# Second group's statistics behind the first convolution, and other slots for the side products of the first scan row

### What does this kernel compute?

```python
shift, scale, gate = jnp.split(silu(c) @ ada_w.T + ada_b, 3, axis=1)
xn = layernorm(x) * (1 + scale[:, None, :]) + shift[:, None, :]
x_in, z = jnp.split(xn @ in_proj_w.T, 2, axis=-1)          # 1024 channels each
u = silu(causal_conv(x_in, conv_w, taps=4) + conv_b)
dt_r, B, C = split(u @ x_proj_w.T)                          # 64, 16, 16
dt = softplus(dt_r @ dt_proj_w.T + dt_proj_b)
# per batch row, channel and each of 16 states n, over the 128 steps t:
h[n] = h[n] * exp(dt * A[n]) + dt * u * B[n]
y = sum_n(h[n] * C[n]) + u * D_param
x = x + gate[:, None, :] * ((y * silu(z)) @ out_proj_w.T)
# the attention layer follows, on this x
```

### What does the change do?

In the setup block the transposes of the second half of the first group's rows stand behind the last condition product and its transposes. The second group's rows get their statistics on VectorE behind the first convolution and are normalised behind the second; ScalarE makes their standard deviation at place 60 of row -2. The fourth convolution of the first group is made like the others, from a whole bank. XI 0 of the second group and Z 0 of the first go from the end of row -1 into row 0, where all side products up to XI 3 get other places and two of the bursts others. A number before the tuple's list is (block j, group offset); the list holds the places of the parts. VectorE's readout with C has one instruction for each state in both kernels.

```diff
--- before.py
+++ after.py
@@ -124,22 +124,29 @@
         ("XN", 1, 2, [35]),
         ("XP", 0, 1, [39, 41, 42, 44]),
         ("DT", 0, 1, [49]),
-        ("XI", 0, 2, [58, 58, 59, 59]),
-        ("Z", 0, 1, [60, 61, 62, 63]),
     ],
 }
 FRONT_CONV = {-2: [(51, 0), (60, 1)], -1: [(11, 2), (25, 3)]}
 FRONT_U = {-2: [(61, 0)], -1: [(11, 1), (25, 2), (36, 3)]}
 
 GATE_AT = [53, 54]
-B_FIRST_AT, XI_HALF_AT = 50, 22
+B_FIRST_AT = 50
 
 HEAD = [
-    ("XI", 1, 1, [0, 0, 0, 0]),
-    ("CV", 0, 1, [0, 0, 0, 0]),
+    ("XI", 0, 1, [0, 0, 1, 2]),
+    ("XI", 1, 1, [4, 4, 5, 5]),
+    ("CV", 0, 1, [6, 6, 6, 7]),
+    ("Z", 0, 0, [11, 11, 12, 12]),
 ]
-HEAD_SLOTS = {("Z", 1, 0): [9, 10, 11, 12], ("CV", 1, 1): [9, 10, 11, 12], ("CV", 2, 1): [15, 15, 16, 16]}
-HEAD_BURSTS = [(6, [("Z", 0, 0), ("CV", 0, 1)]), (14, [("Z", 1, 0), ("CV", 1, 1)])]
+HEAD_SLOTS = {
+    ("DT", 1, 0): [3],
+    ("XI", 2, 1): [9, 9, 10, 10],
+    ("Z", 1, 0): [13, 13, 14, 14],
+    ("CV", 1, 1): [15, 15, 15, 15],
+    ("CV", 2, 1): [17, 17, 17, 17],
+    ("XI", 3, 1): [23, 23, 24, 24],
+}
+HEAD_BURSTS = [(10, [("CV", 0, 1)]), (18, [("Z", 0, 0), ("Z", 1, 0), ("CV", 1, 1)])]
...
@@ -464,9 +469,8 @@
                 if part == 0:
                     wait(pe, xn_done, own * 2 + 2)
                 e = 2 * j + half
-                own_bank = own == 0 and j == 3 and half == 0
                 for k in two:
-                    last = pe.matmul(dA[:, 0, 0, :] if own_bank else out[:, half * GT:(half + 1) * GT], W["in"][:, k, e * P:(e + 1) * P],
+                    last = pe.matmul(out[:, half * GT:(half + 1) * GT], W["in"][:, k, e * P:(e + 1) * P],
                                      xnF[par][:, k, :], start=(k == 0), stop=(k == KD - 1))
             elif kind == "CV":
                 if part == 0:
...
@@ -591,9 +593,8 @@
                     last.then_inc(xn_done, 1)
             elif kind == "XI":
                 wait(act, filled["CV"], own * 4 + (j - 1))
-                e0 = 1 if own == 0 and j == 3 else 0
-                act.activation(xin[j % 2][:, e0:, :, TAPS - 1:].rearrange("p e b t -> p (e b) t"),
-                               src[:, e0 * GT:].rearrange("p (e b t) -> p (e b) t", b=GB, t=P), ACT.Copy).then_inc(xin_done, 1)
+                act.activation(xin[j % 2][:, :, :, TAPS - 1:].rearrange("p e b t -> p (e b) t"),
+                               src[:, :].rearrange("p (e b t) -> p (e b) t", e=2, b=GB), ACT.Copy).then_inc(xin_done, 1)
             elif kind == "O":
                 if last and j == 0:
                     act.wait_ge(st_done0, 2)
...
@@ -679,18 +680,18 @@
 
             def beside(q):
 
+                if at == FIRST and q == 60:
+                    act.wait_ge(st_done0, 1)
+                    act.activation(lnv[:, :], mv[:, :, 1], ACT.Ln, bias=C["eps"][:, 0:1]).then_inc(ln_done0, 1)
+                    act.wait_ge(ln_done0, 1)
+                    act.activation(rstd[:, :], lnv[:, :], ACT.Exp, scale=-0.5).then_inc(rstd_done0, 1)
                 for at_q, items in bursts_at(at):
                     for kind, j, d, bk in items:
                         if q == at_q:
                             soft(kind, j, bank[bk], g + d, (at + d) % 2)
-                if at == -1 and q == XI_HALF_AT:
-                    act.wait_ge(half_rows_then_b, 1)
-                    act.wait_ge(filled["CV"], 2)
-                    act.activation(xin[1][:, 0, :, TAPS - 1:], dA[:, 0, 0, :].rearrange("p (b t) -> p b t", b=GB),
-                                   ACT.Copy).then_inc(half_rows_then_b, 1)
                 if at == -1 and q == B_FIRST_AT + 3:
-                    act.wait_ge(half_rows_then_b, 3)
-                    act.activation(bc[:, 0, 0:2, :], dA[:, 2, :, :], ACT.Copy).then_inc(half_rows_then_b, 1)
+                    act.wait_ge(b_first, 1)
+                    act.activation(bc[:, 0, 0:2, :], dA[:, 2, :, :], ACT.Copy).then_inc(b_first, 1)
                 for at_q, j in FRONT_U.get(at, []):
                     if q == at_q:
                         soft("CV", j, front_conv[j % 2].rearrange("p e t -> p (e t)"), 0, 0)
...
@@ -729,11 +730,6 @@
                         act.activation(x_in[:, b, :], x_in[:, b, :], ACT.Identity, scale=rstd[:, b:b + 1],
                                        bias=nmr[:, b:b + 1]).then_inc(xhat_done, 1)
 
-            if at == FIRST:
-                act.wait_ge(st_done0, 1)
-                act.activation(lnv[:, :], mv[:, :, 1], ACT.Ln, bias=C["eps"][:, 0:1]).then_inc(ln_done0, 1)
-                act.wait_ge(ln_done0, 1)
-                act.activation(rstd[:, :], lnv[:, :], ACT.Exp, scale=-0.5).then_inc(rstd_done0, 1)
...
-        def second_rows():
+        def second_statistics():
 
             dve.wait_ge(x_loaded, 32)
             for b in range(GB):
@@ -792,44 +788,30 @@
             for b in range(GB):
                 last = dve.bn_aggr(mv[:, b, :], stats[:, b, :])
             last.then_inc(st_done0, 1)
+
+        def second_normalised():
+
             dve.wait_ge(rstd_done0, 1)
             for b in range(GB):
                 dve.tensor_scalar(x_second[:, b, :], x_second[:, b, :], mv[:, b, 0:1], rstd[:, b:b + 1], ALU.subtract,
                                   ALU.mult).then_inc(xhat_done, 1)
 
-        def tap(j, t, e, count):
-
-            acc = front_conv[j % 2][:, e, :].rearrange("p (b t) -> p b t", b=GB)
-            src, w = xin[j % 2][:, e, :, t:t + P], C["cw"][:, 2 * j + e, t:t + 1]
-            if t == 0:
-                last = dve.tensor_scalar(acc, src, w, None, ALU.mult)
-            else:
-
-                dve.wait_ge(tap_done, count)
-                last = dve.scalar_tensor_tensor(acc, src, w, acc, ALU.mult, ALU.add)
-            if t < TAPS - 1:
-                last.then_inc(tap_done, 1)
-            return last
-
         def first_conv(j):
 
             dve.wait_ge(xin_done, j + 1)
             wait(dve, u_done, j - 1)
             for t in range(TAPS):
                 for e in range(2):
-                    last = tap(j, t, e, j * 2 * (TAPS - 1) + 2 * (t - 1) + e + 1)
-            last.then_inc(filled["CV"], 1)
-
-        def last_conv(j):
-
-            wait(dve, u_done, j - 1)
-            for e in range(2):
-                if e == 0:
-                    dve.wait_ge(half_rows_then_b, 2)
-                else:
-                    dve.wait_ge(xin_done, j + 1)
-                for t in range(TAPS):
-                    last = tap(j, t, e, (2 * j + e) * (TAPS - 1) + t)
+                    acc = front_conv[j % 2][:, e, :].rearrange("p (b t) -> p b t", b=GB)
+                    src, w = xin[j % 2][:, e, :, t:t + P], C["cw"][:, 2 * j + e, t:t + 1]
+                    if t == 0:
+                        last = dve.tensor_scalar(acc, src, w, None, ALU.mult)
+                    else:
+
+                        dve.wait_ge(tap_done, j * 2 * (TAPS - 1) + 2 * (t - 1) + e + 1)
+                        last = dve.scalar_tensor_tensor(acc, src, w, acc, ALU.mult, ALU.add)
+                    if t < TAPS - 1:
+                        last.then_inc(tap_done, 1)
             last.then_inc(filled["CV"], 1)
 
...
@@ -885,10 +867,11 @@
                         gate_y(g - t // UNITS, j)
                 if at == FIRST and q == 0:
                     initial_values()
-                    second_rows()
                 for at_q, j in FRONT_CONV.get(at, []):
                     if q == at_q:
-                        (last_conv if j == 3 else first_conv)(j)
+                        first_conv(j)
+                        if at == FIRST:
+                            (second_statistics, second_normalised)[j]()
                 if at == -1 and q == UNITS - 1:
                     make_gate()
                 if at >= 0 and inside(at, 2) and q == Q_STATS:
...
@@ -1754,6 +1737,13 @@
 
     @block.tensor
     def _(pe):
+        def turn_rows(j):
+
+            for e in range(2):
+                for b in range(GB):
+                    k, o = 2 * j + e, (e * GB + b) * P
+                    last = pe.transpose(rows_turned[j][:, o:o + P], x[:, b, k * P:(k + 1) * P], C["ident"][:, :])
+            last.then_inc(edge["filled_XN"], 1)
 
         pe.wait_ge(silu_v, 1)
         pe.wait_ge(padded, 1)
@@ -1763,18 +1753,14 @@
                 last = pe.matmul(ps[TR * n:TR * (n + 1), 0:NW], cT[:, c, :], ada[:, c, n * NW:(n + 1) * NW], start=(c == 0), stop=(c == KC - 1))
             if c == KC - 1:
                 last.then_inc(mod_done, 1)
-            if KC - 3 <= c < KC - 1:
-                j = c - KC + 3
+            if c == KC - 3:
                 pe.wait_ge(bn_done, 2 * GB)
-                for e in range(2):
-                    for b in range(GB):
-                        k, o = 2 * j + e, (e * GB + b) * P
-                        last = pe.transpose(rows_turned[j][:, o:o + P], x[:, b, k * P:(k + 1) * P], C["ident"][:, :])
-                last.then_inc(edge["filled_XN"], 1)
+                turn_rows(0)
         pe.wait_ge(mod_copied, 1)
         for h in range(2):
```

(13 more changed lines are left out.)

### What did one profiled run look like?

How to read it: one execution, slowest core, us unless ns; L and a number is a source line. 1 busy time by engine, 2 the same in 40 slices (tenths; PEclk the granted TensorE clock), 3 DMA queues, 4 the chain that set the end, 5 groups by cost and what they waited for, 6 DMA issues and landing times. The chain is left out here.

```text
span 648.5 us, 11320 instructions; the slowest of 8 cores (641.8 to 648.5 us)
## 1 busy us (share of the span) xinstructions
PE 560.2 (86%) x3092; PEld 457.9 (71%) x3092; DVE 546.6 (84%) x743; ACT 439.5 (68%) x971; POOL 486.6 (75%) x227
## 2 busy tenths in 40 slices
PE   2799899779999988999997578797686798999997
PEld 0487788668978777897876465565453777888885
DVE  5383599999999989999989999999994887895754
ACT  1157698897887988798877788687651543464644
POOL 0005989899999999999999999999994643432133
PEclk9789899889999897999998978989798788989899
DMA  8896700003500001420000358000290764032001
GB/s 242 268 260 188 223 2 1 2 3 122 172 2 16 18 1 36 149 80 17 1 18 1 100 159 264 18 17 1 75 274 26 192 154 139 1 99 74 35 32 66
DMA packets 25856, 57.45 MB, mean 89 GB/s; under 512 B 4065, under 2 KB 6529, under 8 KB 25794
## 3 DMA queue, kind: packets, MB, share of 16 engines
q1 hardware_dynamic: 25506, 56.55, 29.2%
q10 hardware_dynamic: 288, 0.18, 0.1%
HBM read 50.28 MB, written 6.44 MB: 87 GB/s over the span
## 5 line engine op out<-in xcount | busy, mean ns | idle before, releaser
L934 POOL TENSOR_TENSOR dbu<-du,bc 128x1024 f32<-128x1024 f32 x128 | 301.1, 2400 | 60.8 <-DVE du L850 60.8
L577 ACT ACTIVATE dA<-dt,c_small 128x256 f32<-128x256 f32 x512 | 213.4, 463 | 40.4 <-DVE hC L775 33.2
L875 DVE TENSOR_TENSOR_SCAN dA<-dA,dbu 128x512 f32<-128x512 f32 x144 | 169.2, 1213 | 9.7 <-ACT dA L577 6.7
L875 DVE TENSOR_TENSOR_SCAN hS<-dA,dbu 128x512 f32<-128x512 f32 x112 | 130.4, 1206 | 10.2 <-ACT dA L577 8.8
L945 POOL TENSOR_TENSOR hS<-hS,bc 128x1024 f32<-128x1024 f32 x56 | 134.4, 2399 | 1.4 <-DVE hS L875 1.4
L395 PE MATMUL Y<-c_ident,hC 128*128 128x128 f32 x576 | 81.5, 297 | 15.0 <-DVE hC L775 15.0
L775 DVE TENSOR_TENSOR hC<-dA,bc 128x512 f32<-128x512 f32 x144 | 91.3, 676 | 0.7 <-PE Y L395 0.7
L395 PEld LDWEIGHTS Y<-c_ident,hC 128*128 128x128 f32 x576 | 73.8, 154 | 22.8 <-issue 20.9
L395 PE MATMUL Y<-c_ident,hS 128*128 128x128 f32 x448 | 64.6, 295 | 14.4 <-POOL hS L945 14.4
L395 PEld LDWEIGHTS Y<-c_ident,hS 128*128 128x128 f32 x448 | 57.2, 154 | 21.1 <-issue 20.4
L469 PE MATMUL side<-sh_tile,sh_weights 128*128 128x256 f32 x248 | 66.2, 422 | 5.4 <-PEq L1864 3.6
(11 more groups left out here) (194 smaller groups left out, 834.0 us busy)
## 6 DMA issues: line engine op xcount, KB each, us to landing
bc<-b_scratch SPq DMA_DIRECT2D x31, 512.0 KB, 4.3
ada<-in_adaT SPq DMA_DIRECT2D x8, 512.0 KB, 10.5
sh_tile<-in_x SPq DMA_DIRECT2D x7, 512.0 KB, 10.3
sh_weights<-in_inT SPq DMA_DIRECT2D x6, 512.0 KB, 10.8
c_out_w<-in_outT SPq DMA_DIRECT2D x1, 2048.0 KB, 16.9
o_scratch<-oS SPq DMA_DIRECT2D x8, 256.0 KB, 2.1
c_conv_w<-in_filmW SPq DMA_DIRECT2D x1, 2048.0 KB, 13.2
sh_weights<-in_filmW SPq DMA_DIRECT2D x1, 2048.0 KB, 20.2
```

The lines of the kernel that those rows point to most:

```text
L577: last = act.activation(dA[:, q % A_RING, e, :], dt[j % 2][:, e, :], ACT.Exp, scale=C["A"][:, 2 * j + e, n:n + 1])
L875: dve.tensor_tensor_scan(out.rearrange("p e t -> p (e t)"), dA[:, q % A_RING, :, :].rearrange("p e t -> p (e t)"), dbu[(q // 2) % B_RING][ ...
L934: gps.tensor_tensor(dbu[p % B_RING][:, :, :, :], du[j % 2][:, :, :].unsqueeze(1).broadcast_to([P, 2, 2, GT]), bc[:, 0, n:n + 2, :].unsquee ...
```

### What were the times without the change?

| | |
|---|---|
| time of three runs, us | 646.47, 665.38, 661.9 (median 661.9) |
| profiled execution, us | 650.09 |
| its span on the slowest core, us (eight cores: 641.8 to 648.5) | 648.5 |
| PE, DVE, ACT, POOL busy in that span, us | 560.2, 546.6, 439.5, 486.6 |
| PE busy of 43 us, from 57 to 100 us | 40.41 |
| POOL busy of 100 us, from 200 to 300 us | 99.66 |
| granted TensorE clock, mean over the span | 0.906 |

### Did it help?

The kernel now needs 1.3% more time.

| | before | after |
|---|---|---|
| times, us | 646.47, 665.38, 661.9, 670.44, 646.0, 648.1 (median 655.0) | 654.61, 675.82, 658.01, 656.96, 656.54, 653.79 (median 656.75) |
| ratio after to before | | 1.0129, 95% interval 1.0094 to 1.0163 |
| profiled execution, its span, us | 650.09, 648.5 | 654.61, 653.1 |

The changed kernel is slower by 1.3%, about 8 us. The ratio compares the executions near the fastest of each kernel, 646.0 to 648.1 us and 653.79 to 658.01 us.

A forecast was written before the change was run, and what follows sets the result against it. GpSimd was taken to set the time from 57 to about 490 us; 1.05 us (first du) plus 0.4 us gave about 1.5 us gained, 0.2%: 660.4 us, range 643 to 666, within 2% at 0.92.

The forecast's parts named there:

- the last one: Whole kernel: the three times before lie 19 us apart, so the range 643 to 666 us is their scatter.
- Earlier first du: Set-up block: GpSimd gets du of the first block, before at 56.62 us, about 1.05 us sooner.
- the set-up transposes: Set-up block: four transposes of 1.12 us leave the last condition product's way, so the block ends about 1.05 us sooner.
- 0 for the statistics and the fourth convolution: Set-up block: moved statistics and whole-bank fourth convolution together gain 0, as TensorE is busy throughout until the last projection.
- The wait for du of block 1: First scan row: GpSimd's wait of 2.61 us goes, because DT 1 moves to place 3.
- come back at block 2 as 5.4 us: First scan row: the 2.61 us return in the wait for du of block 2, 2.86 us before, about 5.4 after.
- The term of 0.4 us for the row: First scan row: 0.4 us gained, added to 1.05 us in the sum.
- The way to the other side: First scan row: CV 2 waits for Z 0's bank until place 18's burst; du of block 2 over 13 us later, 676 us.

The follow-up runs named there:

- the new front and the old row: Changed kernel with the first scan row's places, bursts, XI 0 and Z 0 put back as before; ratio 0.9935, on a later chip 0.9973.
- the new row order with the old front: Kernel before with only the first scan row's new places and bursts, XI 0 and Z 0 moved into it; ratio 0.9965 (0.9945 to 0.9984).

### Why was the prediction wrong?

The prediction was that the change gains 1.5 us or 0.2%, within a scatter that both kernels share. Measured was a loss of 1.3% against the executions near the fastest.

The main cause of the measured loss is the clock, not the order of work. In all six executions of the changed kernel a pair of cores, or two pairs, had a lower mean clock, 0.82 to 0.92, and those cores ended at 648 to 657 us in the five that stayed below 660 us, while the other cores ended by 641.7. In the profiled one the granted clock of that pair was 0.81 between 250 and 404 us, in scan rows in which TensorE was busy 126 of 150 us on a core with a clock of 0.95; GpSimd, which sets the pace, then waited 11.64 us, on the six cores without the stretch 0.00. The three executions of the kernel before that the ratio rests on, 646.0 to 648.1 us, have no clocks listed, but are as long as later ones that had no such pair (645.2 to 650.0), or in one case a pair that cost nothing visible (647.1). So the ratio most likely compares executions that paid for the stretch with executions that did not; for the kernel before this is inferred from the times alone. Like with like the change gains: on a chip where every execution of both kernels had the stretch it measured 0.9898 (0.9876 to 0.9921), and on another, where the two kernels ran side by side, the cores with a mean clock of 0.93 or more had a median of 637.5 us in the changed kernel (16 cores) and 640.5 in the kernel before (48 cores of seven executions). No execution of the changed kernel without the stretch was measured.

Point by point:

- The step that failed is the last one, that the scatter of the three times before is a range around both kernels, with the same mixture. The scatter is mostly two groups: executions in which at least a pair of cores had a mean clock under 0.93, as one held at 0.81 for some 160 us has, and executions in which no core had. The changed kernel had none of the second group in 22 executions; the kernel before had 13 of 48 where the clocks are listed, all of them on two of four chips. The prediction gave the changed kernel no other mixture than before, and TensorE's clock stands nowhere in it. That its range held the measured time says nothing for its mechanism, as it spans both groups.
- Earlier first du: right in direction, but sized too small and laid on the wrong part. It was put at 1.05 us, all from the set-up transposes, with 0 for the statistics and the fourth convolution. The medians over the eight cores of the first trace of each kernel are 57.5 and 55.8 us, 1.6 us earlier. The transposes gave less than their term: the first projection began 0.6 us earlier by the medians (26.9 instead of 27.5 us), and with the transposes alone put back, on another chip, it began 0.3 us later than in the changed kernel there (27.2 and 26.9) and the first du came 0.55 us later; on the slowest core the last product now waited 0.15 us for its DMA. The rest lies between the first projection and the first du, and goes by the clock: in that trace of the kernel before all eight cores were granted about 0.81 from 40 to 48 us, which no run lays on the old front; and on 5 of 16 cores of the kernel before (two traces) TensorE's clock fell to the lower level between 48 and 60 us and GpSimd's first instruction came at 57.9 to 59.6 us, one of them the slowest core of its execution. In eight traces with the new front it fell so on no core of 64. Which part of the new front keeps it up is not shown, as the length of the wait for the last u does not decide it by itself.
- The wait for du of block 1 went, as forecast (2.61 us to none). That it would come back at block 2 as 5.4 us did not happen: 3.21 us were measured there, and 0.6 to 1.0 us at one readout (0.4 before). The term of 0.4 us for the row had no working behind it: the waits named beside it shrink by 0.1 us, from 5.47 to 5.37. From GpSimd's first product to its third block the medians over eight cores are 59.4 us in the kernel before and 58.1 in the changed one, 1.4 us kept. That this is the row order's work is not shown: with the new front and the old row, on another chip, it was 57.6 us.
- On cores without the stretch the scan ended at 485.3 to 489.3 us, before at 488.3 to 493.0; by the medians (487.9 over six cores and 490.2 over eight) 2.3 us are gained, against 1.5 forecast. The size is near, but its parts are not: the set-up transposes gave less than their term, and what lies behind them more.
- The way to the other side that was named, engines stopping in turn at the burst of place 18, is not what happened: on the profiled core du of block 2 came 2.2 us earlier than on that of the kernel before, not 13 later.

What stays open is whether the change makes the stretch more frequent. In the first comparison three of six executions of the kernel before ended at 646.0 to 648.1 us and none of six of the changed kernel below 653. On the chip where the kernel before was free of the stretch in 5 of 11 executions, the changed kernel was in none of 5. On another, the new row order with the old front was free of it in 4 of 11 where the kernel before was in 8 of 13; the new front with the old row had no such pair in two of 4 executions, and in the other two a pair that ended by 643.1 us. That leans to the new row order, but the share differs so much between chips that these counts do not settle it, and nothing here shows what starts the stretch.

The Trainium skill's page "TensorE: Matmul & The Clock Gate", section "Part 1: The HAM clock gate", describes a current limiter that takes a whole die to 13/16 (81.2%) of the clock and holds it while the load lasts. The level agrees with the 0.81 of these traces. Their extent and length do not: cores fell in pairs, one die's other pair staying at 1.00, and the clock came back after 160 to 176 us (in slices of 4 us) while TensorE went on with its work: on one core it issued 182 matmuls in the last 40 us of a stretch and 173 in the 32 us behind it.

### What carries over to other kernels?

Where a program runs on all cores, read the span and granted clock of each core before any ratio is believed: compare cores and executions at the same clock, and ask for enough executions, on more than one chip, to see both groups. A gain of 2 us on the chain is lost in medians that lie 15 us apart from chip to chip, and is read from the undisturbed cores. And a wait of TensorE that looks off the path can cost twice, once itself and once by a lower clock of what follows: in one execution of the kernel before, the same steps ahead of the first row took 8.55 us instead of 6.68 on a core whose clock fell, and its scan ended 4.3 us behind that of a core that had waited longer (2.86 against 2.61 us) and kept its clock. So look at the granted clock behind a wait, not only at the wait's length.

### What did the runs show of the hardware?

The low clock comes in stretches of one length: 160 to 176 us in slices of 4 us, in all the long ones that lie whole in a trace, eight traces in all, and always on both cores of a pair, begun within 12 us of each other. A few slices in them stand at a lower level, none at 1.00. They began between 36 and 80, near 250, near 310 or between 400 and 420 us. What one costs goes by what runs in it: in the traced executions 8 to 15 us in the first three scan rows, about 3 in the last row and the attention layer. The first trace of the kernel before has the same level on cores 0 to 3 in short pieces, 4 to 16 us each, with 1.00 between them, for a mean clock of 0.91 and spans of 642 to 648 us. Chips differ more than the change does: the kernel before had medians of 647.92, 659.22, 649.96 and 662.57 us on four of them.
